# Two exponentials ahead of the four normalising passes in units 6 and 14 of an attention loop

**Profile.** The page is one execution under the profiler, slowest core; times in us unless marked ns, Lnnn a source line. Parts: engine busy times, 40 slices in busy tenths (PEclk is TensorE's granted clock), DMA queues, the critical chain, the costliest instruction groups (busy, mean ns, idle before and its releaser), DMA issues. The chain is left out here.

```text
span 1029.2 us, 23280 instructions
## 1 busy us (share of the span) xinstructions
PE 853.9 (83%) x6326; PEld 560.7 (54%) x6326; DVE 722.3 (70%) x1891; ACT 647.2 (63%) x1306; POOL 610.0 (59%) x635
## 2 busy tenths in 40 slices
PE   2169999989889889789889899863199999899996
PEld 1024445434435434334344443342199999899996
DVE  2157888798698698598788778852466777576764
ACT  3358698677677777767768756721065566556653
POOL 2303375358668658747857857677554555465554
PEclk9669999999999999999999999975599999999999
DMA  5863303404404404402411420251454343333331
GB/s 168 204 136 82 83 22 83 103 27 116 126 22 121 126 22 121 128 23 73 121 56 50 130 69 32 72 172 56 124 131 125 104 110 89 97 103 110 97 110 34
DMA packets 82127, 97.14 MB, mean 94 GB/s; under 512 B 14639, under 2 KB 65466, under 8 KB 82000
## 3 DMA queue, kind: packets, MB, share of 16 engines
q1 hardware_dynamic: 70512, 71.66, 27.6%
q0 software_dynamic: 10048, 22.18, 6.7%
q10 hardware_dynamic: 1440, 1.78, 0.6%
HBM read 40.90 MB, written 25.98 MB: 65 GB/s over the span
## 5 line engine op out<-in xcount | busy, mean ns | idle before, releaser
L648 DVE SCALAR_TENSOR_TENSOR probs<-ps_s,cap 128x1024 f32<-128x1024 f32 x256 | 304.3, 1214 | 70.6 <-PE ps_s L413 46.6
L499 ACT ACTIVATE probs<-probs 128x1024 f32<-128x1024 f32 x256 | 262.5, 1052 | 69.7 <-DVE probs L648 68.5
L1157 ACT ACTIVATE hidT<-ps_h,b_now 128x128 f32<-128x128 f32 x568 | 162.3, 369 | 111.8 <-PE ps_h L1117 70.7
L413 PE MATMUL ps_s<-q_stack,k_stack 128*128 128x512 f32 x512 | 168.1, 445 | 49.8 <-DMA k_stack<-ctx_n 28.5
L896 POOL TENSOR_TENSOR ctx_n<-ctx_n,prod 128x512 f32<-128x512 f32 x112 | 145.1, 1295 | 44.6 <-DVE prod L670 40.1
L1117 PE MATMUL ps_h<-xT,w_now 128*128 128x128 f32 x1136 | 151.8, 277 | 3.8 <-DVE xT L1176 3.8
L1127 PE MATMUL ps_y<-probs,hidT 128*128 x1136 | 151.2, 276 | 0.1
L1117 PEld LDWEIGHTS ps_h<-xT,w_now 128*128 128x128 f32 x1136 | 139.8, 194 | 4.0 <-DVE xT L1176 4.0
L423 PE MATMUL ps_c<-probs,v_sb 128*32 128x512 f32 x1024 | 141.3, 625 | 0.5 <-ACT ctx_sb L505 0.5
L432 PE MATMUL ps_d<-probs,place 128*32 128x512 f32 x1024 | 135.2, 600 | 7.1 <-ACT den_sb L511 7.1
L1127 PEld LDWEIGHTS ps_y<-probs,hidT 128*128 128x128 f32 x1136 | 138.7, 193 | 0.7 <-issue 0.6
(11 more groups left out here) (136 smaller groups left out, 1034.8 us busy)
## 6 DMA issues: line engine op xcount, KB each, us to landing
q_stack<-part SPq DMA_DIRECT2D x128, 128.0 KB
k_stack<-part SPq DMA_DIRECT2D x112, 128.0 KB
rows<-sorted_scratch SPq DMA_DIRECT2D x71, 129.0 KB, 2.1
rows<-sorted_scratch SPq DMA_DIRECT2D x71, 65.0 KB, 1.9
rows<-mid_scratch SPq DMA_DIRECT2D x71, 64.0 KB, 2.2
x_in<-x_dram SPq DMA_DIRECT2D x8, 512.0 KB, 4.0
x_res<-x_dram SPq DMA_DIRECT2D x8, 512.0 KB, 5.1
xy<-adjT_dram SPq DMA_DIRECT2D x6, 512.0 KB, 4.1
```

What stands on the lines that cost most here:

```text
L413: last = pe.matmul(ps_s[hp][:, n, :], k_stack[par][:, h, j * P:(j + 1) * P], q_stack[par][:, h, half * NQ:(half + 1) * NQ], start=True, st ...
L499: act.activation(buf, buf, ACT.Exp).then_inc(probs_ready, 1)
L648: dve.scalar_tensor_tensor(out=probs[:, u % RING, 2 * hp:2 * hp + 2, :], in0=ps_s[hp][:, :, :], scalar=-CLIP, in1=c, op0=ALU.max, op1=ALU. ...
L1157: act.activation(hidT[:, n % 2, m, :], ps_h[n % 2][m // 2][:, m % 2 * P:m % 2 * P + P], ACT.Gelu, bias=b1_now[:, n % 4, m:m + 1]).then_inc ...
```

**Old kernel.**

| what | value |
|---|---|
| median of 3 runs (lowest to highest) | 1029.23 us (1025.71 to 1031.61) |
| the profiled execution's own time | 1031.25 us |
| its span | 1029.2 us |
| PE busy | 853.9 us (83%) |
| DVE busy | 722.3 us (70%) |
| ACT busy | 647.2 us (63%) |
| POOL busy | 610.0 us (59%) |
| exponentials, 256 | 262.5 us busy, 1052 ns each |

**Computes.**

```python
# x: (8, 1024, 128); 4 heads of 32; dense softmax with a floor where adj == 0
xn = layernorm(x)
q, k, v = xn @ Wq.T + bq, xn @ Wk.T + bk, xn @ Wv.T + bv           # split into 4 heads
s = where(adj == 0, -10, clip(q @ k.T / sqrt(32), -10, 10))
ctx = softmax(s) @ v
x2 = x + layernorm(ctx @ Wo.T + bo + xn) * gamma + beta
y = layernorm(x2)                                                   # the "second rows"
top2 = top_k(y @ Wg + bg, 2)                                        # of 8 experts
out = x2 + sum of the two experts of softmax(top2) * (gelu(y @ W1 + b1) @ W2 + b2)
```

**Change tried.** In units 6 and 14 `norm_of_y` moves behind the exponential of pair 1. The operations, their sizes, tiles and semaphores are the same.

```diff
@@ act, body(b, par, first, last, tail), inside the loop over s
                         take_context(*before(b, s, 2))
                     if not tail:
                         probabilities(b, s, 0)
+                    if not tail:
+                        probabilities(b, s, 1)
                     if not first and s in (6, 14):
                         norm_of_y(b - 1, 1 - par, s // 8)
-                    if not tail:
-                        probabilities(b, s, 1)
                     if runs("xT", b, first, last, tail) and s in (1, 2):
                         norm_of_x(b + 1, s - 1)
```

**Outcome.** Slower: a run takes 0.75% more time than it did.

The changed kernel takes 1036.46 us (median of 6 runs, 1034.83 to 1039.39) against 1027.74 us for the kernel before in the same session (6 runs, 1025.71 to 1031.61). The ratio is 1.0075, with a 95% interval of 1.0056 to 1.0093: slower by 0.75%, that is 7.7 us (5.8 to 9.6). The two medians themselves lie 8.7 us apart, inside that interval.

What follows compares the result with a forecast made beforehand. The prediction took PE to set the pace in the attention. To about 1029.5 us it added 7 x 1.05 = 7.4 us at most, less some 2 us, and forecast 1034.5 us, range 1029.5 to 1037.5 us.

Steps and rivals of the forecast that it cites:

- The cause: Unit 14: PE reaches the second rows' transposes before ACT has normalised them; its wait grows from 1.88 to about 2.9 us.
- Unit 6: no effect: Unit 6: the swap delays the tiles by 1.05 us, but their transposes come seven units on, so it costs nothing.
- One exponential: ACT in unit 14: the tiles are done one exponential later, about 1.05 us.
- 7 x 1.05 = 7.4 us at most: Unit 14 of bodies 1 to 7: the delay of 1.05 us summed, 7.4 us at most.
- I take off some 2 us: Deduction of some 2 us for batches in which something else would have held PE anyway soon after.
- The counter-argument: Next batch's start: keys land after PE in most batches, replacing its extra wait; about 1029.5 us; within 0.5% had chance 0.44.

**Why the prediction was right, and where it was off.**

**The cause was named rightly.** The change makes the kernel 7.7 us slower (ratio 1.0075, interval 1.0056 to 1.0093) because TensorE, in order, reaches the transposes of the second rows in unit 14 of each batch's 16 units before ScalarE has normalised them, and the change sets another exponential in front of them: TensorE's wait goes from 1.88 to 2.83 us in each of seven batches, 6.65 us in all. Three kinds of run show it. With the swap in unit 14 alone the kernel was as slow (ratio 1.0070). With the tiles normalised ahead of both exponentials it was faster than before (0.9951), and the wait was 0.94 us. With the transposes put off to unit 15, so that TensorE never waits for the tiles, the kernel before and the changed kernel came out at 1029.52 and 1029.08 us, so that the order on ScalarE made no difference that these runs resolve.

**Unit 6: no effect, right as far as the runs resolve it.** The prediction gave the same swap in unit 6 no cost, as its transposes come seven units later. With only unit 14 swapped, the slowdown was that of both, 0.70% beside 0.75%, and in the trace the four tiles of unit 6 end at 231.86 us, 28 us ahead of their transposes.

**One exponential is 0.95 us here, not 1.05.** The prediction took the duration of one exponential, 1.05 us, as the delay of what follows. Consecutive instructions of ScalarE overlap a little in the profile: in the kernel before, pair 0's exponential starts at 266.34 us and ends 1.07 us later, at 267.41, but the tiles behind it start at 267.29. What the neighbour pays is the spacing from start to start, 0.95 us. Seven times that is 6.65 us, not 7.4.

**"7 x 1.05 = 7.4 us at most" was no bound.** The step left out TensorE's clock. Around the longer wait the granted clock fell in 6 of 7 batches, against 3 of 7 before, and the matmuls behind it ran at 1.2 GHz for a while. This is seen in the rows: eight context matmuls in 1.94 us instead of 1.06, granted clock 0.70 and 0.57 in windows where the kernel before has 1.00. In the three batches where the clock newly fell, that cost 1.36, 1.27 and 1.58 us. Cut at the same landmarks in both traces, the seven stretches around these waits are 8.74 us longer after the change.

The Trainium skill, page "TensorE: Matmul & The Clock Gate", section "HAM oscillation — how this bites in real kernels", tells of a kernel in which every wait for data puts TensorE back to its half-rate clock, so that the next work starts slow. The traces agree on the direction, with 0 of 7 falls around a wait of 0.94 us, 3 of 7 around 1.88 and 6 of 7 around 2.83. They don't show a wait to be the only occasion: with the transposes put off to unit 15, the clock also fell in the first and the seventh batch, where TensorE had stood still for no more than 0.34 us just before.

**"I take off some 2 us" was right in mechanism, and in size by luck.** It was meant for batches in which something else would have held TensorE anyway soon after, and no working stood behind the 2 us. In six batches 1.94 us came back in this way, in TensorE's waits in front of the next batch's first scores (border waits): two waits for the keys, of 0.38 and 1.00 us, disappeared, and one of 3.99 us became 3.43. This last one is no wait for keys, which had landed as it began; it lies where the program's loop jumps back. The account of the traces is thus 6.65 us of longer waits, less 1.94 us, and 4.03 us of rest, nearly all where the clock newly fell. Without the clock it would be 4.71 us, near the 5.4 us that the forecast added up (7.4 less 2); the clock is what the forecast of 1034.5 us lacked, and its range, up to 1037.5, was wide enough to hold it.

**The counter-argument, that the key stacks land late and swallow the delay, holds the other way round.** Of the first six borders in the kernel before, three had no wait over 0.3 us, the keys having landed 1.2 to 2.5 us before TensorE came to them; only two had a wait for keys, 0.38 and 1.00 us. A delay finds little to hide in there, but a gain is swallowed. With the tiles ahead of both exponentials, four borders waited 1.26 to 1.90 us for the keys, and the one at the loop's jump 4.19 us. With the wait taken away altogether, five waited 1.61 to 2.64 us for the keys, and the clock fell in all seven batches: 13.2 us of removed waiting (7 x 1.88) was worth 2.7 us (0.1 to 5.4).

**What to carry to other kernels.**

In an in-order engine that paces the loop, look for the instruction whose input comes last, and ask of every reordering on the producer which of its results that instruction reads: here a result needed at once was put behind one needed two units later. A wait on the pacing engine is priced by its length, by the clock after it, and less by what already waits behind it; two traces cut at the same landmarks in each batch show these three apart. The same place can have a price for a delay and hardly a reward for a gain, when the next wait in line is already close.

**What the runs showed of the hardware.**

TensorE's granted clock fell from 2.4 to 1.2 GHz around the wait in unit 14 in 3 of 7 batches where it lasted 1.88 us, in 6 of 7 at 2.83 us and in none of 7 at 0.94 us, in a kernel whose TensorE is busy 83% of the span. Nor does it take a wait of this length: with the transposes put off it fell in two batches after idle times of 0.34 us at most. One fall cost 1.2 to 1.6 us, more than the 0.95 us by which the wait had grown.

Instructions of ScalarE overlap in the profile: an exponential of 128x1024 lasts 1.05 us and delays the next instruction by 0.95 us. Where the program's loop jumped back, TensorE and VectorE stood still for some us (3.99 and 5.96 us in the kernel before) though the next keys had landed.
